# Two-layer attention kernel: k and v convolved ahead of q, the direct q prepared during the convolutions

## The diff under test

The convolutions of k and v of all four quads run first, then those of q. So k and v of the attended heads are evicted by ScalarE (v was VectorE's), and the denominators of the attended q (`den`) come in steps 19, 21, 23 and behind the last convolution. The direct q of all eight chunks is taken by GpSimd at the end of the projection and staged in QA, which is free until the gather. ScalarE applies the ReLU; four chunks share one denominator bank of 32 rows each (`fd`), inverted at once; TensorE spreads the inverse over the channels (`spread`), VectorE multiplies, ScalarE makes the high plane and GpSimd the low one, both stored over the planes of k and v in QKV (DIRECT_SPLIT). The pads of k and v are cleared again for the second pair. The gathers of all quads stand behind the last convolution. Direct and attended products use four pairs of banks; direct runs three chunks ahead, its first four chunks behind the last convolution. The low plane of QA is made by VectorE for even chunks and by GpSimd for odd ones.

```diff
-QRING = 4
-OBANK = (0, 2, 6)
+OBANK = (4, 0, 2, 6)
...
+SPREAD_FIRST = {9: (0,), 10: (2,), 11: (4,), 12: (5,), 13: (6,)}
+SPREAD_LAST = {9: (1,), 10: (3,), 13: (7,)}
...
         def slot_steps(s):
...
-                      3: [("direct", 0, 1), ("fd", 0, 3), ("high", 0, 2), ("low", 0, 2)]}.get(s - 2 * CONVS, [])
+            steps = {2: [("dkv", DU - 2, 0), ("dturn", 0, 0)],
+                     3: [("dkv", DU - 1, 0), ("relu", 0, 0), ("relu", 1, 0)],
+                     4: [("turn", 0, 0), ("relu", 2, 0), ("relu", 3, 0)],
+                     5: [("weights", 0, 0), ("relu", 4, 0), ("relu", 5, 0)],
+                     6: [("fd", 0, 0), ("relu", 6, 0), ("relu", 7, 0)],
+                     7: [("fd", 1, 0)],
+                     17: [("trans", 3, 0)],
+                     18: [("trans", 3, 1)],
+                     19: [("den", 0, 0), ("den", 0, 1)],
+                     21: [("den", 1, 0), ("den", 1, 1)],
+                     23: [("den", 2, 0), ("den", 2, 1)],
+                     LAST: [("direct", 0, 0), ("den", 3, 0), ("den", 3, 1), ("direct", 1, 0), ("direct", 2, 0),
+                            ("direct", 3, 0)]}.get(s, [])
+            for q in range(QUADS):
+                at = s - 4 * q
+                if at in (5, 6):
+                    if q < QUADS - 1:
+                        steps = steps + [("trans", q, at - 5)]
+                if at == 8:
+                    steps = steps + [("kv", q, 0), ("kv", q, 1)]
+                if at == 9:
+                    steps = [("sel", q, 0)] + steps
+                if at == 10:
+                    steps = [("p", q, 0)] + steps
+                if s == (18, 20, 22, 23)[q]:
...
...
-                if c >= QRING:
-                    pool.wait_ge(s_fql, pp * NC + c + 1 - QRING)
-                elif c == 0:
-                    pool.wait_ge(s_conv, pp * CONVS + CONVS + 1)
-                pool.tensor_tensor(QF[:, c % QRING, :].rearrange("p (b w) -> p b w", w=W),
-                                   padded(2, 0, HB8 * bh, HB8, t), padded(2, 1, HB8 * bh, HB8, t),
-                                   ALU.add).then_inc(s_qf, 1)
+                if c == 0:
+                    pool.wait_ge(s_plo, (pp + 1) * TY * NC)
+                pool.tensor_tensor(staged(c).rearrange("p (b w) -> p b w", w=W), padded(2, 0, HB8 * bh, HB8, t),
+                                   padded(2, 1, HB8 * bh, HB8, t), ALU.add).then_inc(s_qf, 1)
+            def direct_low(pp, c):
+                if c == 0:
+                    for part in (s_ct, s_cl):
+                        pool.wait_ge(part[1], (pp * (CONVS // 2) + 4) * 32)
+                pool.wait_ge(s_nh, pp * NC + c + 1)
...
-                            if ty == 2 and q >= 2:
-                                for half in range(2):
-                                    act.wait_ge(s_qa[half][q % 2], (pp * (QUADS // 2) + q // 2) * 32)
-                            act.activation((OK[:, :] if ty == 0 else OQ[:, q % 2, :]).rearrange("p (a b) -> p a b", a=2),
-                                           PS[:, 2 * (n % 2):2 * (n % 2) + 2, :], ACT.Relu, scale=SCA[:, 0:1]).then_inc(s_ev[ty], 1)
+                            if n == 2 * QUADS:
+                                act.wait_ge(s_bm, (pp + 1) * NC)
+                            if n == 2 * QUADS + 2:
+                                act.wait_ge(s_at, (pp + 1) * 2 * QUADS)
+                            banks = 1 if n == CONVS - 1 else 2
+                            to = (OK[:, :], OV[:, :], OQS[q])[ty][:, 0:banks * C]
+                            act.activation(to.rearrange("p (a b) -> p a b", a=banks), PS[:, 2 * (n % 2):2 * (n % 2) + banks, :],
+                                           ACT.Copy if ty == 1 else ACT.Relu, scale=SCA[:, 0:1]).then_inc(s_ev[ty], 1)
                     if last_pair(img, pair):
...
+            def parts(pp, k):
+                hi = OQ[:, 1, k * C:(k + 1) * C]
+                dve.wait_ge(s_fex, pp * 2 + k + 1)
+                V.tensor_copy(hi.bitcast(F32R), PS[:, 7, :]).then_inc(s_dhi, 1)
+                dve.wait_ge(s_dhi, pp * 7 + 2 + k)
+                V.scalar_tensor_tensor(out=DW2[:, k, :], in0=hi, scalar=const(MINUS), in1=PS[:, 7, :], op0=ALU.mult,
+                                       op1=ALU.add).then_inc(s_dw, 1)
+            def attended_low(pp, d):
+                dve.wait_ge(s_fah, pp * NC + d + 1)
+                V.tensor_tensor(QAL[:, d % 2, :], attended(d), QAH[:, d % 2, :].bitcast(F32), ALU.subtract).then_inc(s_fald, 1)
...
+                        if what == "fd":
+                            parts(pp, q)
+                        if what == "spread":
+                            dve.wait_ge(s_bc, pp * NC + q + 1)
+                            V.tensor_tensor(staged(q), staged(q), PS[:, 7, :], ALU.mult).then_inc(s_bm, 1)
+                        if what == "den" and q == QUADS - 1:
+                            if h == 0 and last_pair(img, pair):
...
+                                variance(img * 2 + 3)
+                            if h == 0:
+                                dve.wait_ge(s_conv, pp * CONVS + CONVS + 2)
+                                V.tensor_scalar(OQS[q][:, C:2 * C], PS[:, 3, :], 0.0, SCA[:, 0:1], ALU.max, ALU.mult).then_inc(s_evd, 1)
                             dve.wait_ge(s_dex, i + 1)
-                            part = OQ[:, q % 2, h * C:(h + 1) * C]
-                            V.tensor_tensor(part, part, DN[:, h, :], ALU.mult).then_inc(s_qd, 1)
+                            part = OQS[q][:, h * C:(h + 1) * C]
+                            V.tensor_tensor(part, part, DN[:, h, :], ALU.mult).then_inc(s_qdv, 1)
                     if s % 2 == 1 and 2 <= n + 1 < CONVS:
...
+                def update(d, k):
+                    t, bh = d % RB, d // RB
+                    xs = rows(X[:, k, :], HB8 * bh, HB8, t)
+                    V.scalar_tensor_tensor(out=xs, in0=PS[:, OBANK[d % 4] + k, :].rearrange("p (b w) -> p b w", w=W),
+                                           scalar=VEC[:, 7, k:k + 1], in1=xs, op0=ALU.mult, op1=ALU.add).then_inc(s_fin, 1)
...
-                        normal_low(pp, c)
-                    if 4 <= c + 1 < NC:
-                        normal(pp, c + 1)
-                    if last and c == 3:
+                    dve.wait_ge(s_fo, pp * NC + d + 1)
+                    update(d, 0)
+                    if d % 2 == 0 and d + 2 < NC:
+                        attended_low(pp, d + 2)
+                    update(d, 1)
...
+            def denominator(pp, k):
+                pe.wait_ge(s_rl, pp * NC + 4 * (k + 1))
+                pe.wait_ge(s_dks, pp * 2 + 2)
+                if k == 1:
+                    pe.wait_ge(s_dw, pp * 2 + 1)
+                for x in range(4):
+                    last = MM_(PS[32 * x:32 * x + 32, 7, :], DMD[:, :], staged(4 * k + x), start=True, stop=True)
+                last.then_inc(s_fd, 1)
+            def spread_over(pp, c):
+                pe.wait_ge(s_dw, pp * 2 + 2)
+                if c >= 1:
+                    pe.wait_ge(s_bm, pp * NC + c)
+                x = c % 4
+                MM_(PS[:, 7, :], BCR[32 * x:32 * x + 32, :], DW2[32 * x:32 * x + 32, c // 4, :], start=True,
+                    stop=True).then_inc(s_bc, 1)
             def direct(pp, d):
...
+                        last = MM_(PS[:, OBANK[d % 4] + k, :], PD[:, a, k * P:(k + 1) * P], direct_half(b, d),
                                    start=((a, b) == SPLIT[0]), stop=False)
-                last.then_inc(s_fqu, 1)
...
                     for k in range(KT):
                         for a, b in SPLIT:
...
-                    if 3 <= e + 2 < NC:
-                        direct(pp, e + 2)
+                    if 4 <= e + 3 < NC:
+                        direct(pp, e + 3)
```

More of the change, by code:

```diff
@@ L62 @@
 CONVS = QUADS * TY
[L63 removed]
+LAST = 2 * CONVS
+VALUES_AT = RB * 2 * (NB + 1) * WP // 2
 STEPS = PAIRS * CONVS // 2
@@ L77 @@
 CSC = CROW + 32
-E_RMS, E_DEN, E_GN, L_XS0, L_RMS, CNUM = range(6)
+CBC = CSC + 6
+E_RMS, E_DEN, E_GN, L_XS0, L_RMS, MINUS, CNUM = range(7)
 def constants():
-    a = np.zeros((P, CSC + CNUM), np.float32)
+    a = np.zeros((P, CBC + P), np.float32)
     r = np.arange(P)
@@ L97, in constants @@
     a[:, CROW:CROW + 32] = row[:, None] == np.arange(32) % RB
-    a[:, CSC:] = [1e-12, 1e-15, 1e-5, math.log(XS0), math.log(CH ** 0.5)]
+    a[:, CSC:CSC + MINUS] = [1e-12, 1e-15, 1e-5, math.log(XS0), math.log(CH ** 0.5)]
+    a[:, CSC + MINUS] = -1.0 * (r % 32 >= 16)
+    a[:, CBC:CBC + P] = r[:, None] % 16 == place
     return a
@@ L121, in two_layers @@
         XN = sb("XN", [P, NC, 2, KT, C], F16)
+        with nc.sbuf_tensor("DIRECT_SPLIT", [P, VALUES_AT + N], F32R) as dq:
+            pass
         QKV = sb("QKV", [P, TY, RB, 2, NB + 1, WP], F16)
-        with nc.sbuf_tensor("QAH_SPLIT", [P, (QRING + 4) * C], F32R) as qah:
+        with nc.sbuf_tensor("QAH_SPLIT", [P, 4 * C], F32R) as qah:
             pass
@@ L358, in two_layers @@
         s_fex = sem("s_fex")
```

(120 more changed lines are left out.)

234 lines of the change are left out of this document (86 added, 148 removed).

## The computation

```
# layer 1, x: (16, 256, 64, 64)
x   = x + L1(group_norm(x))
qkv = conv1x1(x, w_qkv)                        # 768 channels
dw  = depthwise conv 5x5 of qkv; agg = grouped 1x1 (96 groups of 8) of dw
t   = concat([qkv, agg]) as 64 heads of q, k, v with 8 channels each
q, k = relu(q), relu(k); v = [v, 1]
kv  = sum over the pixels of k * v
out = (q @ kv)[:-1] / ((q @ kv)[-1] + 1e-15)
y   = batch_norm(conv1x1(out, w_proj))         # 512 to 256 channels
```

## Baseline

| | before |
|---|---|
| time, median of three runs | 918.33 us |
| span of the profiled execution (slowest core) | 910.1 us |
| TensorE busy | 765.5 us (84%) |
| VectorE busy | 680.0 us (75%) |
| ScalarE busy | 458.1 us (50%) |
| GpSimd busy | 317.6 us (35%) |
| share of the chain that ended last: PE / DVE | 58% / 24% |

### Profiler output for the unedited kernel

One profiled execution on the slowest core, in us unless ns is written; L12 is line 12 of the kernel. 1 busy time (PEld: TensorE's weight loads), 2 busy tenths in 40 slices (PEclk: granted clock), 3 DMA queues, 4 the chain that ended last, 5 costly groups with the idle time before them and its releaser, 6 DMA issues.

```text
span 910.1 us, 27155 instructions; the slowest of 8 cores (899.6 to 910.1 us)
## 1 busy us (share of the span) xinstructions
PE 765.5 (84%) x11810; PEld 447.8 (49%) x11810; DVE 680.0 (75%) x1068; ACT 458.1 (50%) x714; POOL 317.6 (35%) x331
## 2 busy tenths in 40 slices
PE   0588694998998999898798979489999799989986
PEld 0256442464545646444465754246544464645444
DVE  4899668767777756699778984876767785678786
ACT  0687593635456443124568747454443644422562
POOL 0769967300144200014259705760013440001432
PEclk9999796999999999999899989799999999999999
DMA  8142440026642022784138100002555200266416
GB/s 253 53 129 49 99 146 0 7 70 147 147 115 61 1 47 66 204 229 124 36 107 244 46 2 0 1 1 68 121 138 147 71 1 2 68 142 160 113 37 183
DMA packets 58181, 82.72 MB, mean 91 GB/s; under 512 B 6864, under 2 KB 35280, under 8 KB 57040
## 3 DMA queue, kind: packets, MB, share of 16 engines
q1 hardware_dynamic: 58064, 80.99, 33.4%
HBM read 31.06 MB, written 13.11 MB: 49 GB/s over the span
## 4 chain that ended last, share of the span: by engine, by line
PE 58%; DVE 24%; issue 7%; ACT 4%; POOL 2%; DMA 2%; SPq 1%; DVEq 0%; POOLq 0%; ACTq 0%
PE PS L1643 15%; PE PS L1561 12%; DVE CT L1122 6%; PE PS L1670 4%; PE PS L1508 4%; PE PS L1741 3%; PE PS L1750 3%; PE PS L1585 2%; PE PS L1491 2%; PE PS L1475 2%; PE PS L1436 2%; DVE ST L1030 2%; PE PS L1628 2%; PE PS L1518 2%; DMA XN<-in_x 1%
## 5 line engine op out<-in xcount | busy, mean ns | idle before, releaser
L1643 PE MATMUL PS<-CT,CW 64*32 64x512 f16 x5760 | 181.3, 384 | 19.6 <-issue 10.9
L702 POOL TENSOR_TENSOR OQ<-OQ,DN 128x512 f32<-128x512 f32 x24 | 32.5, 1352 | 384.9 <-ACT DN L904 384.9
L1122 DVE COPY CT<-CT 32x2176 f16<-32x2176 f16 x192 | 152.2, 793 | 10.4 <-DMA CT<-QKV 4.4
L1643 PEld LDWEIGHTS PS<-CT,CW 64*32 64x32 f16 x5760 | 81.2, 93 | 91.5 <-issue 37.6
L1561 PE MATMUL PS<-XN,W 128*128 128x512 f16 x528 | 115.3, 379 | 4.5 <-DVE QKV L1132 3.5
L1132 DVE SCALAR_TENSOR_TENSOR QKV<-PS,QKV 128x512 f16<-128x512 f32 x96 | 65.3, 690 | 48.4 <-ACT QKV L871 48.4
L871 ACT ACTIVATE QKV<-PS 128x512 f16<-128x512 f32 x96 | 56.9, 597 | 72.1 <-PE PS L1561 67.6
L1561 PEld LDWEIGHTS PS<-XN,W 128*128 128x128 f16 x528 | 51.0, 98 | 68.4 <-DVE QKV L1132 5.1
L897 ACT ACTIVATE KTb<-PS 128x512 f32<-128x512 f32 x32 | 19.1, 595 | 90.8 <-PE PS L1585 90.8
L715 POOL TENSOR_TENSOR QAL_SPLIT<-QA,QAH_SPLIT 128x512 fp32r<-128x512 f32 x28 | 39.7, 1419 | 67.2 <-ACT QAH_SPLIT L932 67.2
L1491 PE MATMUL PS<-QS_SPLIT,PD 128*128 128x512 f32 x192 | 55.2, 427 | 7.1 <-ACT QS_SPLIT L801 4.2
(11 more groups left out here) (179 smaller groups left out, 1537.7 us busy)
## 6 DMA issues: line engine op xcount, KB each, us to landing
CT<-QKV SPq DMA_DIRECT2D x192, 144.5 KB, 2.8
X<-in_x SPq DMA_DIRECT2D x4, 2048.0 KB, 11.6
QA<-OQ SPq DMA_DIRECT2D x64, 128.0 KB, 3.1
out_y<-X SPq DMA_DIRECT2D x16, 512.0 KB, 4.4
CW<-wc_split SPq DMA_DIRECT2D x48, 160.0 KB, 3.3
XN<-in_x SPq DMA_DIRECT2D x14, 512.0 KB, 6.3
WPA<-in_wpa SPq DMA_DIRECT2D x16, 128.0 KB, 3.2
wc_split<-CW SPq DMA_DIRECT2D x24, 80.0 KB, 1.8
```

Source lines behind the costliest of these rows:

```text
L1122: V.tensor_copy(CT[to:to + 32, m, :, h, 0:NB * WP], CT[low:low + 32, m, :, h, WP:(NB + 1) * WP]).then_inc(s_cth, 1)
L1643: last = MM_(PS[32 * g:32 * g + 32, 2 * m + R, :].rearrange("p (b w) -> p b w", w=W), CW[64 * R:64 * R + 64, n % CWR, g % 2, a, dx, :], mv ...
```

## Forecast, written ahead of the run

The prediction took TensorE to bound the kernel: 918 us, less 36 for shorter tails in four pair passes, plus 18 for work moved into the convolutions, gives 900 us, range 884 to 917.

## On the chip

Change in run time: +3.9%.

The kernel became slower: 952.1 us (948.83 to 953.37, five runs) for 918.33, a ratio of 1.0386 with a 95% interval of 1.0366 to 1.0406. The prediction was 900 us.

A forecast was written before the change was run, and what follows sets the result against it.

The forecast's parts named there:

- The tail: From a pass's last convolution to the next projection: forecast to shorten by 9 us a pass, 36 us in all.
- The gap from the last convolution to the first attended product: First part of each pass's tail: forecast to fall from 13.4 us to 10.5, with four direct products running beside it.
- The attended stretch: Second part of each tail, 23.7 us before: eight attended and four direct products, forecast about 17.7 us with one wait.
- The sum of the gain: Forecast saving from the shorter tails of the four pair passes: 9 us a pass, 36 us in all.
- the charge for the convolutions: Work moved into the convolution stretch, which TensorE nearly fills: forecast to cost 4.5 us a pass, 18 us in all.
- The sums of the denominators in two groups: In the convolution stretch, eight denominators become two groups: forecast about 2.3 us if the four column tiles overlap.
- The spreads: Eight spreads on TensorE in the convolution stretch: forecast 0.5 us each, with their gaps and short waits.
- GpSimd's low planes: Among sixteen GpSimd passes forecast to move beside VectorE's row copies in the convolution stretch; given no separate price.
- the 2 to be won back: The step with last transposes and denominators but no convolutions between them: forecast to shorten by some 2 us.
- the way to the other side: Row copies slow beside GpSimd's passes; convolution stretch grows 11 us a pass, giving about 926 us; chance of slower 0.18.

## Looking back

### Why the prediction was wrong

**The main cause.** The kernel became slower because preparing the direct q inside the convolutions costs far more there than the shorter tail gives back. The convolution stretches grew from 301.3 to 360.4 us (sum of the four passes, median core). Without the direct denominators they take 316.0 us, with GpSimd's low planes 16 columns wide instead of 512 they take 339.4, and with both left out so 299.7, as before the change, and the kernel then takes 883.8 us. So the denominators cost 44.4 us and the low planes 21.0, against 32.2 us won in the tail. (Taken out together they save 60.7 us, a little less than the sum.)

**The tail came out nearly as forecast.** The gap from the last convolution to the first attended product was estimated at 10.5 us and measured 10.1 in three of four passes (13.4 before). The attended stretch was estimated at 17.7 us and takes 19.1 to 20.0 (23.8 to 26.3 before). The sum of the gain, 36 us forecast, is 32.2. The estimate allowed one wait of some 0.9 us in the attended stretch; in the third pass core 0 has two, 0.78 us for GpSimd's low plane of QA and 0.80 us for VectorE's update of X.

**The step that failed** is the charge for the convolutions, 4.5 us a pass; the runs show 14.8 (59.1 over 4). Its terms:

- The sums of the denominators in two groups were put at 2.3 us a pass, and their work on TensorE is 2.1 (8.5 us in all). What was missed is the chain behind them: sum, two ScalarE passes, two VectorE passes, the second sum in the same PSUM bank, and the same again, with the row copies of the next convolution behind it in VectorE's order. Leaving the spreads out and keeping this chain, and then leaving it out too, shows 5.0 us a pass for it (19.9 over 4).
- The spreads were put at 0.5 us each with their waits, 4 us a pass. TensorE's work on them alone is 4.1 (16.5 us over four passes on core 3), so nothing was left for the waits, 2.1 a pass (8.3 us): each spread needs the bank that the multiplication before it still reads. Spreads and multiplications together cost 6.1 (24.5 over 4), of which VectorE's multiplications are 2.5.
- GpSimd's low planes were charged with almost nothing: 4.5 less the 2.3 and 4 above, plus the 2 to be won back, leaves 0.2 us. They cost 5.2 us a pass. A row copy that takes 0.72 us takes 1.35 to 1.82 beside them, and with 16-column low planes the mean copy fell from 862 to 740 ns. The prediction had read this slowing from the trace of the kernel before, where two copies took 2.88 us at 704 us, and named it as the way to the other side, but gave it no price in its sum.
- Of the 2 us a pass to be won back at the last transposes, little can be seen: without denominators and low planes the stretch is 0.4 us a pass below that of before, with the last quad's selection and output weights now in it.
- TensorE's clock has no term in the sum. After the waits it fell to its lower level, 1.2 GHz. Over the four convolution stretches (mean of the cores) it stood there for 24.1 us after the change and for 3.8 before, and a convolution product took 627 ns there (median), 381 at the upper level. By these numbers I estimate that some 8 of the 59.1 us were lost at the clock; they are part of the costs above and not a further one.

The forecast for the other side, 926 us, named a true cause but was too small as well: it put the growth at 11 us a pass and laid all of it on the row copies beside GpSimd, and the low planes are a third of the 14.8.

**Not the order.** A rival was that k and v of all quads ahead of q bunch VectorE's work. The run without denominators and with short low planes keeps that order, and its convolutions take 299.7 us for 301.3. The moved work in the old order was not tried.

**Moving the split did not cure it.** With the split of the inverse put behind the row copies, and the spreads two steps later, the kernel took 954.04 us. On core 3 the wait for copies fell from 28.7 to 2.1 us, while the spreads' wait for products rose from 8.3 to 23.2: a chain between engines that pass one bank to and fro was late in both places. Still TensorE was idle for less (9.5 us instead of 13.1 in the third pass), and the same convolutions took 197.0 busy us instead of 188.1, at a granted clock of 0.92 in that pass instead of 0.98. So the clock took back what the move had saved; why it fell more often there is not shown.

**How a low pass stops a copy.** Two passes on core 3 in the third pass, each seen by itself (start us, us, engine, line):

```profile
697.99 1.27 POOL L639 TENSOR_TENSOR DIRECT_SPLIT<-QA,DIRECT_SPLIT 128x512 fp32r<-128x512 f32 x1 [49.58 <-ACT DIRECT_SPLIT L849]
705.40 1.74 POOL L639 TENSOR_TENSOR DIRECT_SPLIT<-QA,DIRECT_SPLIT 128x512 fp32r<-128x512 f32 x1
```

The copy that starts 0.03 us behind the first pass takes 1.82 us instead of 0.72 and ends only behind it. Where passes follow each other, the two engines take turns and both wait: the copies at 706.05, 707.76 and 709.47 take 1.68 to 1.69 us each, and a pass 1.74 instead of 1.27. The Trainium skill, "SBUF — State Buffer", in its section on who interferes with whom, says that of a GpSimd instruction and a VectorE one that uses the pair of ports they share, the first to issue takes the pair for the whole instruction and the other blocks. The trace agrees by the copy of 1.82 us.

**What stays open.** 26.9 of the 33.8 us are found in the median core. The rest lies in the slowest core, and how much of it the change itself causes was not tried.

### What to carry to other kernels

Work moved out of a tail into a stretch that another engine keeps full is paid there by its chain as well as by its busy time (here the sums took 2.1 us of work a pass and cost 5.0): write down who waits for whom, which buffer or bank passes between them, and what stands behind it in each engine's order. If small copies of VectorE feed TensorE, price what a train of GpSimd passes does to them: here a copy of 0.72 us took some 1 us more beside low passes. Look at the granted clock too when a wait has been moved and the time has not. Before such a move, time the stretch with the moved work left out: here 883.8 us against 952.1, with convolutions of 299.7 us as before, shows at once that the order costs them nothing and that the work in it is too dear.

### What the runs showed of the hardware that was not expected

Four products into 32 rows each of one bank took 1.06 us together (8.5 us for eight such groups), where the kernel before spent 1.13 us on each product of full width. So the four column tiles overlap here for f32.

Who is stopped depends on who starts first. On core 0 GpSimd's staging passes (L630) run beside single copies; a copy that starts at 640.89 takes 0.72 us, and the pass that starts at 640.95 takes 1.57, where two passes beside no copy took 2.05 together:

```profile
640.89 0.72 DVE L1165 COPY CT<-CT 32x2176 f16<-32x2176 f16 x1
```

```profile
640.95 1.57 POOL L630 TENSOR_TENSOR QA<-QKV 128x512 f32<-128x512 f16 x1
```

The Trainium skill says in the same section of "SBUF — State Buffer" that issue order decides who blocks; the trace agrees by these two rows. Over the eight cores 219 of 221 copies beside staging passes took 0.7 us, while 168 of 232 beside the low passes, which run back to back, took 1.7 or more.

A short wait costs more than its own length where the clock falls after it: two waits of 2.34 and 2.56 us were followed by 80 convolution products in 3.77 us instead of 2.38.
